# Silu and bias in one ScalarE instruction, transposed tokens under the attention projection, and a four-column-group z for the 32-token tile

## What was changed

Four things are changed.

1. **Activation.** ACT computes Silu with the bias as its per-partition operand straight from `bank_s` into `act2`: two instructions for each block j, one per 128 hidden rows. The bias matmuls of `hidden`, `own_block` and its making on POOL, `th` and DVE's `silu` go away. The scale in `residual` becomes 0.25, since `act2` no longer holds twice the value. Silu is loaded as another table than Exp and Tanh, so ACT loads a table ahead of each group of Silus in the slots (four loads) and loads Exp again ahead of the next slot's exponentials (three loads, slots 4, 6 and 9).
2. **Tokens.** `attention_out` starts with the two token blocks as transposes (`is_transpose`) and lets the two `Wo` matmuls accumulate on them; the wait for `ctxT` stands behind the transposes.
3. **z of tile 0.** The eight matmuls of the 32-token tile are put into four 32-partition groups of `bank_z`, two rounds of four. ACT copies the four partial sums to `z_parts`, and one matmul against four stacked identities adds them into `bank_w`. The eight stand at the end of slot 3 now (`FIRST_Z_AT`) and the sum in slot 4 (`FIRST_SUM_AT`), where it is ahead of `attention_out(3)` and behind the first half of tile 1.
4. **Loads.** The feed-forward bias comes with the other vectors, turned into columns with them; the path bias alone is split into bf16 parts.

```diff
-    BOTH_HALVES_AT = {4: 0, 6: 2, 9: 4, 11: 6}
+    FIRST_Z_AT, FIRST_SUM_AT = 3, 4
+    BOTH_HALVES_AT = {6: 2, 9: 4, 11: 6}
...
         def z_bank(b):
-            return bank_w if b == OUTS - 1 else bank_z
+            return bank_w if b in (0, OUTS - 1) else bank_z
...
-            pool.wait_ge(consts, N_CONST)
-            bias_step_done(pool.memset(own_block[:], 0.0))
-            pool.wait_ge(bias_step, 8)
-            for part in range(PARTS):
-                some = own_block[32 * part:32 * (part + 1)]
-                bias_step_done(pool.affine_select(out=some, in_=some, compare_op=ALU.not_equal, fill=1.0, base=0,
-                                                  pattern=[[1, FQ], [0, PAIR]], channel_multiplier=-1))
-                pool.wait_ge(bias_step, 9 + part)
...
+                if t == FIRST_SUM_AT:
+                    pe.wait_ge(res_ready, 1)
...
             def attention_out(b):
                 w = width(b)
                 done = (first_token(b) + w - 1) // R + 1
+                if b > 0:
+                    pe.wait_ge(hnT_ready, b)
+                for e in range(E2):
+                    mm(bank_o[0:w, e * 128:(e + 1) * 128], hT[:, e, tokens_of(b)], ident[:], start=(e == 0), stop=False,
+                       is_transpose=True)
                 pe.wait_ge(ctxT_ready, done)
                 if b == 0:
                     pe.wait_ge(wo_in, 16)
-                else:
-                    pe.wait_ge(hnT_ready, b)
-                mm(bank_o[0:w, 0:D], ctxT[:, 0, tokens_of(b)], wo[:, 0, :], start=True, stop=False)
-                mm(bank_o[0:w, 0:D], ctxT[:, 1, tokens_of(b)], wo[:, 1, :], start=False, stop=False)
-                mm(bank_o[0:w, 0:128], hT[:, 0, tokens_of(b)], ident[:], start=False, stop=False)
-                mm(bank_o[0:w, 128:D], hT[:, 1, tokens_of(b)], ident[:], start=False, stop=True).then_inc(attn_psum, 1)
+                mm(bank_o[0:w, 0:D], ctxT[:, 0, tokens_of(b)], wo[:, 0, :], start=False, stop=False)
+                mm(bank_o[0:w, 0:D], ctxT[:, 1, tokens_of(b)], wo[:, 1, :], start=False, stop=True).then_inc(attn_psum, 1)
...
                 block = hidden_block(p, j)
-                mm(block, bias_parts[:, (j // 2) * 128:(j // 2 + 1) * 128],
-                   own_block[:, 2 * (j % 2):2 * (j % 2) + 2, 0:n], start=True, stop=False)
                 for i in range(2):
                     f = 2 * j + i
                     for e in range(E2):
-                        last = mm(block[:, i], w1[:, e, f * 128:(f + 1) * 128], hnT[p % 2][:, e, 0:n], start=False,
-                                  stop=(i == 1 and e == E2 - 1))
+                        last = mm(block[:, i], w1[:, e, f * 128:(f + 1) * 128], hnT[p % 2][:, e, 0:n], start=(e == 0),
+                                  stop=(e == E2 - 1))
                 last.then_inc(y_psum, 1)
 
+            def first_feed_forward_out():
+                pe.wait_ge(act_ready, 4)
+                pe.wait_ge(dequant, 3)
+                pe.wait_ge(hT_ready, E2 * CHUNKS)
+                for r in range(FB // 4):
+                    for i in range(4):
+                        last = mm(bank_z[32 * i:32 * i + FIRST, 0:D], act2[:, 4 * r + i, in_pair(0)], w2[:, 4 * r + i, :],
+                                  start=(r == 0), stop=(r == FB // 4 - 1))
+                    last.then_inc(z_psum, 1)
+
+            def sum_first_z():
+                pe.wait_ge(stacked_set, 4)
+                pe.wait_ge(z_parts_ready, 1)
+                pe.wait_ge(ctxT_ready, FIRST_SUM_AT)
+                mm(bank_w[0:FIRST, 0:D], stacked[:], z_parts[:], start=True, stop=True).then_inc(z_summed, 1)
+
             def feed_forward_out(b, q):
                 w = width(b)
                 pe.wait_ge(act_ready, 4 * (b // 2) + 2 * q + 2)
-                if q == 0 and 0 < b < OUTS - 1:
+                if q == 0 and b == 1:
+                    pe.wait_ge(z_parts_ready, 1)
+                if q == 0 and 1 < b < OUTS - 1:
...
+                if a == FIRST_SUM_AT:
+                    sum_first_z()
                 if a in OUT_AT and a not in BOTH_HALVES_AT:
                     attention_out(OUT_AT[a])
+                if a == FIRST_Z_AT:
+                    first_feed_forward_out()
...
-            def tanh_of(p, j):
+            def silu_of(p, j):
                 act.wait_ge(y_psum, 4 * p + j + 1)
-                if 4 * p + j > 1:
-                    act.wait_ge(act_ready, 4 * p + j - 1)
-                act.activation(th[j % 2][:, :, 0:pair_width(p)], hidden_block(p, j), ACT.Tanh, scale=0.5).then_inc(th_ready, 1)
+                if p > 0:
+                    act.wait_ge(z_psum, 4 * p)
+                for i in range(2):
+                    f = 2 * j + i
+                    last = act.activation(act2[:, f, 0:pair_width(p)], hidden_block(p, j)[:, i], ACT.Silu,
+                                          bias=b1_col[:, f:f + 1])
+                last.then_inc(act_ready, 1)
...
                 phi_columns(a)
+                if a == FIRST_Z_AT + 1:
+                    act.wait_ge(z_psum, 2)
+                    act.activation(z_parts[:], bank_z[:, 0:D], ACT.Copy).then_inc(z_parts_ready, 1)
+                if a - 1 in HIDDEN_AT:
+                    act.preload_act_table(ACT.Exp)
                 exponentials(a)
...
                 if a in HIDDEN_AT:
+                    act.preload_act_table(ACT.Silu)
                     for j in range(4):
-                        tanh_of(HIDDEN_AT[a], j)
+                        silu_of(HIDDEN_AT[a], j)
...
-            def silu(p, j):
-                dve.wait_ge(th_ready, 4 * p + j + 1)
-                if p > 0:
-                    dve.wait_ge(z_psum, 4 * p)
-                n = pair_width(p)
-                stt(out=act2[:, 2 * j:2 * j + 2, 0:n], in0=th[j % 2][:, :, 0:n], scalar=1.0, in1=hidden_block(p, j),
-                    op0=ALU.add, op1=ALU.mult).then_inc(act_ready, 1)
-
             def residual(b):
                 w = width(b)
-                dve.wait_ge(z_psum, 2 * b + 2)
+                if b == 0:
+                    dve.wait_ge(z_summed, 1)
+                else:
+                    dve.wait_ge(z_psum, 2 * b + 2)
...
+            dve.wait_ge(ident_set, 2)
+            for i in range(4):
+                some = slice(32 * i, 32 * (i + 1))
+                dve.tensor_copy(stacked[some, :], ident[some, some]).then_inc(stacked_set, 1)
...
-                if a in HIDDEN_AT:
-                    silu(HIDDEN_AT[a], 0)
                 if a in SECOND_HALF_AT:
                     final(SECOND_HALF_AT[a])
-                if a in HIDDEN_AT:
-                    for j in range(1, 4):
-                        silu(HIDDEN_AT[a], j)
-                if a in BOTH_HALVES_AT:
-                    residual(BOTH_HALVES_AT[a])
-                    measure_residual(BOTH_HALVES_AT[a])
+                even = 0 if a == FIRST_SUM_AT else BOTH_HALVES_AT.get(a)
+                if even is not None:
+                    residual(even)
+                    measure_residual(even)
```

More of the change, by code:

```diff
@@ L164, in vit_block @@
         BIAS = 32 * PARTS
[L165 to L171, removed]
+        bias_f = sb("bias_f", [BIAS, HD])
+        bias_rest = sb("bias_rest", [BIAS, HD])
+        bias_mid = sb("bias_mid", [BIAS, HD], BF16)
+        bias_parts = sb("bias_parts", [BIAS, HD], BF16)
         each_token = sb("each_token", [BIAS, R], BF16)
@@ L174, in vit_block @@
         b2_quarter = sb("b2_quarter", [128, D])
-        th = [sb(f"th{i}", [128, 2, PAIR]) for i in range(2)]
         act2 = sb("act2", [128, FB, PAIR])
+        z_parts = sb("z_parts", [128, D])
         res = sb("res", [128, D])
@@ L481, in values_and_signs @@
                 mm(bank_p[0:n, 0:D + HD], hT[:, 1, columns(t)], wvp[:, 1, :], start=False, stop=False)
-                mm(bank_p[0:n, D:D + HD], each_token[:, 0:n], path_bias, start=False, stop=True).then_inc(proj_psum, 1)
+                mm(bank_p[0:n, D:D + HD], each_token[:, 0:n], bias_parts[:], start=False, stop=True).then_inc(proj_psum, 1)
             def turn_phi(t):
@@ L668, in _ @@
                 act.dma_start(vec_rows[i * E2:(i + 1) * E2], vec).then_inc(vec_in, 16)
+            act.dma_start(vec_rows[4 * E2:N_VEC], fc1_bias.rearrange("(f p) -> f p", p=128)).then_inc(vec_in, 16)
             act.wait_ge(bias_step, 1)
             for part in range(PARTS):
-                act.dma_start(bias_f[32 * part:32 * part + 1, 2 * 128:BIAS_COLS],
-                              bp.rearrange("(o n) -> o n", o=1)).then_inc(bias_in, 16)
-                act.dma_start(bias_f[32 * part:32 * part + FQ, 0:2 * 128].rearrange("i (q p) -> i q p", q=2),
-                              fc1_bias.rearrange("(q i p) -> i q p", i=FQ, p=128)).then_inc(bias_in, 16)
+                act.dma_start(bias_f[32 * part:32 * part + 1], bp.rearrange("(o n) -> o n", o=1)).then_inc(bias_in, 16)
             act.preload_act_table(ACT.Exp)
@@ L761, in _ @@
             for j in range(4):
-                tanh_of(OUTS // 2 - 1, j)
```

(21 more changed lines are left out.)

17 lines of the change are left out of this document (9 added, 8 removed).

## The program it belongs to

```python
h = tok_ref(x, W, b, cls_token, pos_embedding)          # 32 x 37 x 256
h = _layernorm(h + attn_ref(h, Wp, bp, Wv, Wo))         # ctx @ Wo is added to h
def ffn_ref(x, ...):
    hn = (x - mu) * rsqrt(var + EPS) * ln_gamma + ln_beta
    y = silu(hn @ w1 + fc1_bias)                        # 256 -> 1024
    z = y @ w2 + fc2_bias                               # 1024 -> 256
    return x + 0.5 * z
h = _layernorm(h + ffn_ref(h, ...))
```

## Baseline

| | |
|---|---|
| median of three executions | 166.48 us |
| profiled execution: time | 166.23 us |
| profiled execution: span, first to last instruction | 164.5 us |
| busy PE / PEld / DVE / ACT / POOL | 156.2 / 122.8 / 94.7 / 48.0 / 54.7 us |
| chain that ended last, by engine | PE 83%, DVE 6%, DMA 3%, POOL 3%, issue 2% |

### Profiler output for the unedited kernel

The page is one execution under the profiler, slowest core; times in us unless marked ns, Lnnn a source line. Parts: engine busy times, 40 slices in busy tenths (PEclk is TensorE's granted clock), DMA queues, the critical chain, the costliest instruction groups (busy, mean ns, idle before and its releaser), DMA issues.

```text
span 164.5 us, 3024 instructions
## 1 busy us (share of the span) xinstructions
PE 156.2 (95%) x1156; PEld 122.8 (75%) x1156; DVE 94.7 (58%) x176; ACT 48.0 (29%) x105; POOL 54.7 (33%) x129
## 2 busy tenths in 40 slices
PE   5899999999999999999999999999999999999980
PEld 5575876866676896578887787887888888878860
DVE  0424387556797946768437686844868445643242
ACT  0503124431425135115226136124313221032100
POOL 5008801303263504464106325502643105540011
PEclk9999999999999999999999999999999999999997
DMA  5999999900000000000000000000000000000000
GB/s 157 257 246 248 229 339 387 379 20 0 0 2 8 0 0 4 0 8 4 32 0 0 4 32 0 4 32 0 0 32 6 32 0 0 32 4 32 0 32 32
DMA packets 5633, 10.67 MB, mean 65 GB/s; under 512 B 751, under 2 KB 4436, under 8 KB 5364
## 3 DMA queue, kind: packets, MB, share of 16 engines
q1 hardware_dynamic: 5146, 10.07, 20.7%
q10 hardware_dynamic: 474, 0.41, 0.9%
HBM read 9.27 MB, written 1.21 MB: 64 GB/s over the span
## 4 chain that ended last, share of the span: by engine, by line
PE 83%; DVE 6%; DMA 3%; POOL 3%; issue 2%; SPq 0%; ACT 0%; POOLq 0%
PE bank_s L571 19%; PE bank_z L588 19%; PE bank_z L465 5%; PE bank_p L480 3%; PE bank_s L508 3%; DMA x_rows<-in_x 3%; PE bank_s L439 3%; PE bank_w L522 3%; PE bank_s L566 3%; PE bank_p L454 2%; PE bank_p L481 2%; PE bank_o L537 2%; PE bank_w L588 2%; PE bank_o L538 2%; PE bank_w L526 2%; PE bank_z L454 2%
## 5 line engine op out<-in xcount | busy, mean ns | idle before, releaser
L571 PE MATMUL bank_s<-hnT,w 128*128 128x256 f32 (+1 forms) x160 | 35.2, 363 | 0.0
L588 PE MATMUL bank_z<-w,act 128*128 128x256 f32 (+1 forms) x144 | 33.6, 381 | 0.0
L571 PEld LDWEIGHTS bank_s<-hnT,w 128*128 128x128 f32 x160 | 28.9, 190 | 5.0
L588 PEld LDWEIGHTS bank_z<-w,act 128*128 128x128 f32 (+1 forms) x144 | 25.1, 182 | 4.7 <-issue 0.4
L862 DVE SCALAR_TENSOR_TENSOR act<-th,bank_s 128x512 f32<-128x512 f32 (+1 forms) x20 | 13.0, 648 | 20.2 <-ACT th L726 20.1
L355 POOL TENSOR_TENSOR rstd<-var,exponents 128x3 f32<-128x3 f32 (+1 forms) x10 | 8.9, 891 | 42.8 <-DVE var L846 42.8
L726 ACT ACTIVATE th<-bank_s 128x512 f32<-128x512 f32 (+1 forms) x20 | 11.3, 565 | 32.3 <-PE bank_s L571 32.3
L833 DVE RECIPROCAL recip<-bank_w 128x222 f32<-128x222 f32 (+1 forms) x11 | 16.4, 1495 | 1.2 <-PE bank_w L526 1.2
L465 PE MATMUL bank_z<-xT,wT 128*128 128x288 f32 x48 | 12.9, 415 | 0.0
L710 ACT ACTIVATE phi_q<-bank_p 128x222 f32<-128x222 f32 (+1 forms) x11 | 3.9, 351 | 29.7 <-PE bank_p L490 29.7
L720 ACT ACTIVATE probs<-bank_s 111x888 f32<-111x888 f32 (+1 forms) x11 | 9.8, 888 | 9.1 <-PE bank_s L508 9.1
(11 more groups left out here) (113 smaller groups left out, 243.7 us busy)
## 6 DMA issues: line engine op xcount, KB each, us to landing
x_rows<-in_x SPq DMA_DIRECT2D x5, 576.0 KB, 11.5
q<-in_L_ffn_fc_q SPq DMA_DIRECT2D x2, 1024.0 KB, 19.1
s<-in_L_ffn_fc_scales SPq DMA_DIRECT2D x2, 1024.0 KB, 21.3
out<-fin SPq DMA_DIRECT2D x9, 128.0 KB, 1.7
x_rows<-in_x SPq DMA_DIRECT2D x2, 288.0 KB, 4.5
w_rows<-in_L_tok_W SPq DMA_DIRECT2D x2, 256.0 KB, 6.7
w_rows<-in_L_tok_W ACTq DMA_DIRECT2D x1, 256.0 KB, 2.9
wvp<-in_L_attn_Wv SPq DMA_DIRECT2D x1, 256.0 KB, 8.5
```

The lines of the kernel that those rows point to most:

```text
L571: last = mm(block[:, i], w1[:, e, f * 128:(f + 1) * 128], hnT[p % 2][:, e, 0:n], start=False, stop=(i == 1 and e == E2 - 1))
L588: last = mm(z_bank(b)[0:w, 0:D], act2[:, f, in_pair(b)], w2[:, f, :], start=(f == 0), stop=(f == FB - 1))
```

## On the chip

Run time went down by 4.8%.

| | before | after |
|---|---|---|
| median of four executions each | 166.93 us (166.31 to 167.93) | 159.01 us (158.56 to 160.36) |
| ratio, 95% interval | | 0.9523 [0.9450, 0.9595] |
| profiled execution: time, span | 166.23, 164.5 us | 160.36, 158.6 us |
| from PE's transposes of tile 1 to the last matmul | 107.09 us | 99.49 us |

The forecast was 158.8 us, within 157.7 to 160.8. It held. That the median lies only 0.2 us from it is closer than the four executions lie to each other, and in part luck; the length of the stretch, 7.60 us less where 7.7 was forecast, is the better test.

The account below looks back on a forecast made before the run. PE's list was taken to bound the kernel from 52.79 us to the last matmul; 3.9 + 1.6 + 2.2 = 7.7 us off 166.23, plus 0.25 to the median, gave 158.8 us, range 157.7 to 160.8.

Parts of the forecast that it names:

- bias matmuls off PE: In the hidden blocks of all five pairs, removing the bias matmuls from PE saves 3.9 us.
- transposes, eight tiles: In attention_out, the token pair takes 0.25 us instead of 0.45; eight tiles save 1.6 us (0.8 to 1.8).
- z of tile 0: On PE, 3.57 us become 0.95 for eight matmuls plus 0.43 for the sum, saving 2.2 us.
- sum over the stretch: From PE's transposes of tile 1 to the last matmul, the three savings add to 7.7 us.
- The bound: From 52.79 us to the last matmul PE sets the pace, idle only 0.06 us in 107.09.
- what PE saves ahead of the stretch only lengthens a wait: Before 52.79 us, PE's savings only lengthen its 0.25 us wait at tile 1's transposes.
- The sign that 52.8 would stay within 0.3 of its place: The start of PE's transposes of tile 1, at 52.8 us, moves by no more than 0.3.
- The tight place: Slot 4 at attention_out(3): ACT's copies ready at 67.62 us, needed at 67.78, hiding the load with 0.16 us to spare.
- The turn of tile 3: PE's transposes of tile 3: possible at 71.61 us after DVE's norm, PE arrives at 71.77; fits, barely.
- The dearer load: Each table switch costs 2.6 us, not 1.283; attention_out(3) waits 1.2 us, time 160.4 us; chance 0.14.
- The two rivals on PE: Accumulated-on transposes cost what the matmuls did (160.4 us, chance 0.05); z's column groups not side by side (161.4, chance 0.03).
- The slower rival: Exp loads delay exponentials in slots 4, 6, 9; 168.2 us, 1% slower, at a 5.1 us load; chance 0.02.

Follow-up runs that it names:

- no_switch: The changed kernel with Tanh in place of Silu and none of the seven new table loads; 158.87 us, ratio 0.9537.
- loads_x4: The changed kernel with four table loads instead of one ahead of the exponentials of slots 4, 6 and 9; median 171.28 us, ratio 1.0075.
- loads_x2: The changed kernel with two table loads instead of one ahead of the exponentials of slots 4, 6 and 9; 159.97 us, ratio 0.9619.
- t_only: The kernel before with only the tokens as transposes in attention_out; 165.0 us, ratio 0.9887.
- z_only: The kernel before with only z of tile 0 in four column groups and one summing matmul; 164.56 us, ratio 0.9859.
- w2_later_pair: The changed kernel with dequantisation of the first half of w2 moved on DVE from slot 2 to slot 3; 158.39 us, ratio 0.9446.

## Review

### Why the prediction was right, step by step

| step | forecast | measured |
|---|---|---|
| bias matmuls off PE | 3.9 us | 0.57 + 4 x 0.87 = 4.05 in the trace; 4.00 alone |
| transposes, eight tiles | 1.6 us | 8 x 0.23 = 1.84 in the trace; 1.62 alone |
| z of tile 0 | 2.2 us | 3.57 - 1.00 - 0.55 = 2.02 in the trace; 1.89 alone |
| sum over the stretch | 7.7 us | 7.60 |

**The bound.** That PE's list sets the pace behind tile 1's transposes was the step on which all others stood. It is shown by the additivity of the three edits and by the 0.04 us of idle time left. That what PE saves ahead of the stretch only lengthens a wait is shown too: the wait for tile 1's norm grew from 0.25 to 0.70, and the 11.90 us of the chain did not change; alone, the transposes give it 0.69, and the other two edits leave it at 0.25. The sign that 52.8 would stay within 0.3 of its place failed in the profiled execution (54.49); no_switch (52.94) and loads_x4 (52.97) keep it.

**The terms.** The transposes cost 0.22 a pair, the lower end of the range and not the 0.25 taken. z was mis-sized the other way: the eight take 1.00, not 0.95, and the summing matmul 0.55, not 0.43. The row that it was priced by is one of two equal matmuls in a run, and this one stands alone between work of other shapes. The kernel before shows such a difference too: behind the 32-column matmuls of z a `Wo` matmul takes 69.00 to 69.53 = 0.53 us (and the row below), where the two in a row of the prediction take 0.43 each. That the change of shape is the cause is read from these rows and was not tested.

```profile
69.53 0.60 PE L538 MATMUL bank_o<-wo,ctxT 128*128 128x256 f32 x2
```

The measured terms sum to 7.91; 0.31 of it is lost again in gaps of less than 0.15 us, such as the turn of phi in slot 4 (64.20 to the next piece 0.34 instead of 0.28) and its like. The prediction had left a few tenths for these. So the 7.60 comes as close to 7.7 as it does because two terms turned out larger, one smaller and the short waits took their part: the mechanism is shown, the closeness of the sum is in part luck.

**The tight place.** 0.16 us of room at `attention_out(3)` was forecast, 0.86 are there. ACT's list had been summed one full duration after the other. From the start of `turn_phi` to the end of `hnT` that made 5.22 us; the trace has 64.20 to 68.91 = 4.71, since ACT starts an instruction some 0.1 us before the one ahead of it ends (64.65 + 0.36 against 64.90). PE came 0.19 us later than forecast, the sum and the gap above. 0.51 + 0.19 is the difference. The bound was meant as an upper one and held as such; as an estimate it was five times too tight. The turn of tile 3, forecast with 71.77 - 71.61 = 0.16 to spare, has no wait: its norm ended at 73.63, PE came at 73.79. This is the tighter place of the two, as loads_x2 shows, where it lost 0.30 us.

**The rivals.** The dearer load fell. In the trace the next instruction stands right behind each load, and without the loads the stretch is shorter by 0.01 us. The 1380 ns of drain that the Trainium skill ("ScalarE: Activation LUTs", What ACT_TABLE_LOAD costs) puts beside each load show in no row here, with one load or with four. Nor would it have stayed unseen: loads_x2 adds 1.28 us to each of the three switches and lengthens the stretch by 0.80 us. The two rivals on PE fell with t_only and z_only. The slower rival's mechanism is real, but its point is far away, at four loads; its price was 3.7 us in slot 4 and 2.85 in slots 6 and 9, and it took 2.98, 2.57 and 1.55 there. At all three the room had been taken too small.

### What to carry to other kernels

Where one engine has no idle time over a long stretch, price what leaves its list start to start and add it up, then spend the rest of the effort on the few places where a feeder's list grew: here a serial sum of ACT's durations was an upper bound, half a microsecond above the trace in 5. A table load ahead of an instruction that waits for another engine's result is free as far as that wait reaches, so ask how far behind it the first reader stands, and then the next ones: with two loads the second reader, by way of DVE, cost 0.30 us beside the 0.40 of the first. A wait just ahead of the stretch swallows what is saved ahead of it; look for what the chain in front of the wait could do later.

### What the runs showed of the hardware that was not expected

Loads in a row cost 1.283 us each and next to nothing between: four in 5.15 us. A load overlaps neither neighbour: in slot 4 of the changed kernel it starts 0.02 us behind the end of the copy of `z_parts` (65.23 + 0.39 against 65.64) and the exponentials 0.01 us behind its own end, where two activations in a row overlap by some 0.1 us.

The start of the program varies. In the profiled execution of the changed kernel PE's matmuls between about 5 and 11 us ran slower: the six transposes below took 1.22 us against 0.71 and 0.72 for the same shape before, and the four matmuls behind them 2.27 against 1.45, at a granted clock that the window's row gives as 1.00. These are rows of PE's timeline:

```profile
7.48 1.22 PE L434 MATMUL bank_s<-ident,x_pat 96*128 96x96 f32 x6
8.49 2.27 PE L449 MATMUL bank_p<-xT,wT 128*128 128x288 f32 x4
```

By the projection matmuls of `bank_z` that follow (11.75 us, before 10.06) the changed kernel is 1.69 us behind, which is the 1.70 us by which its stretch began later. In w2_later_pair a lower clock stands in one such row: 0.66 from 10 to 15 us by its windows, a mean over the two levels of 1.2 and 2.4 GHz, behind five us in which PE was busy 3.41 of them at 1.00:

```profile
5.00:10.00 5.00, 3.41 (x18) 2.29 (x17) 1.35 (x3) 1.87 (x3) 0.00 (x0) 1.00 1.03 221
10.00:15.00 5.00, 5.00 (x15) 3.58 (x15) 0.96 (x1) 0.00 (x0) 2.01 (x6) 0.66 1.06 186
```

But six transposes took 1.22 us there too at 5.18, and in loads_x2 at 5.34, in rows of the clock that give 1.00; so these rows do not account for the slower pieces. The stretch begins at 52.97 in loads_x4 and at 52.94 in no_switch, which have the same start of the program, so it is no property of the change; what sets it in one execution and not in the next stays open.
